# A graph network on one core: first tables in overlapped chunks, a two-way maximum scan on 34 partitions, and reordered node stages

## The edit

Three parts. In `node_tables` x comes in 14 chunks, PE turns it straight from the loaded tile, ACT takes the turned tile, k/v and xT have two buffers, the loops are written out and PE turns step i+1 before the products of step i; weights, node_vec and the edge lists are loaded from ACT's queue. In `attention` the forward and the backward maximum are one scan over 34 partitions (rows 0 and 1 forward, 32 and 33 over the reversed order); ACT writes the reversed scores into PSUM and turns the backward maxima round again, PE turns both back, DVE takes the lesser of the two differences; the sums have two PSUM buffers while psT and psQ have one each; the order of the bodies on PE, ACT and DVE changes; the edge pass stores a second, reversed list of breaks. In `node_stage` the small loads move from SP's queue to ACT's, ahead of everything else, doubling moves from POOL to ACT, and the mid stage gets two buffers for hT, a PSUM tile for each gate and its own order.

```diff
 # find_breaks
-            return nc.vector.tensor_scalar(node_now, node_now, NEG, None, ALU.mult)
+            us.then(nc.vector.tensor_scalar(node_now, node_now, NEG, None, ALU.mult))
+            now, back = (t.rearrange("p (u k) -> p u k", k=4 * P) for t in (node_now, node_before))
+            us.then(nc.vector.tensor_copy(back[:, :, 1:4 * P], now[:, :, 4 * P - 1:0:-1]))
+            return nc.vector.memset(back[:, :, 0:1], NEG)
 # attention, ACT
+        def turned_scores(q, r):
+            act.wait_ge(score_turned, q + 1)
+            nc.scalar.copy(psS[BACK:ROWS, 0:RUN], psS[0:HEADS, RUN - 1::-1]).then_inc(score_back, 1)
+        def turned_maxima(q, r):
+            act.wait_ge(scanned, q + 1)
+            used(act, m_ready, q - 1)
+            nc.scalar.copy(fore[r % 2][:], best[r % 2][BACK:ROWS, RUN - 1::-1]).then_inc(fore_ready, 1)
...
-            nc.scalar.activation(faded[r % 2][:], fade_slot, ACT.Exp)
+            nc.scalar.activation(faded[r % 2][:], fade_slot, ACT.Relu, scale=-1.0).then_inc(fade_cut, 1)
             nc.scalar.activation(w[...], dd[r % 2][:], ACT.Exp).then_inc(ex_ready, 1)
+            act.wait_ge(fade_cut, q + 1)
+            nc.scalar.activation(faded[r % 2][:], faded[r % 2][:], ACT.Exp, scale=-1.0).then_inc(fade_ready, 1)
...
             if live(q + 2):
                 turned_hot(q + 2, (r + 2) % 8)
+            if live(q - 1):
+                turned_scores(q - 1, (r - 1) % 8)
             if live(q - 2):
                 weights(q - 2, (r - 2) % 8)
+            if live(q - 1):
+                turned_maxima(q - 1, (r - 1) % 8)
 # attention, PE
         def turn_back(q, r):
-            pe.wait_ge(scanned, q + 1)
+            pe.wait_ge(fore_ready, q + 1)
...
+            nc.tensor.matmul(m_slot[:, 0, :], b[0:HEADS, 0:P], c["ident"][0:HEADS, 0:HEADS], start=True, stop=True)
+            for j in range(1, 4):
+                nc.tensor.transpose(m_slot[:, j, :], b[0:HEADS, j * P:(j + 1) * P], c["ident"][0:HEADS, 0:HEADS])
             for j in range(4):
-                nc.tensor.matmul(m_slot[:, j, :], top_[r % 2][:, j * P:(j + 1) * P], c["ident"][0:HEADS, 0:HEADS], start=True, stop=True)
-            nc.tensor.matmul(fade_slot, fade[r % 2][:], c["ident"][0:HEADS, 0:HEADS], start=True, stop=True).then_inc(m_ready, 1)
+                nc.tensor.transpose(m_back[:, j, :], f[:, j * P:(j + 1) * P], c["ident"][0:HEADS, 0:HEADS])
+            nc.tensor.matmul(fade_slot, carry[r % 2][:], c["ident"][0:HEADS, 0:HEADS], start=True, stop=False)
+            nc.tensor.matmul(fade_slot, f[:, 0:1], minus[:], start=False, stop=True).then_inc(m_ready, 1)
...
         def body(q, r, k):
             if live(q + 1):
                 query(q + 1, (r + 1) % 8)
-            if live(q - 1):
-                turn_back(q - 1, (r - 1) % 8)
             if live(q):
                 turn_scores(q, r)
             if live(q - 2):
                 sum_up(q - 2, (r - 2) % 8)
+            if live(q - 1):
+                turn_back(q - 1, (r - 1) % 8)
             if live(q + 3):
                 turn_hot(q + 3, (r + 3) % 8)
 # attention, DVE
-            nc.vector.tensor_tensor_scan(now[:], cut[r % 2][:, 0:RUN], psS[0:HEADS, 0:RUN], last[:, RUN - 1:RUN], ALU.add, ALU.max).then_inc(prefix_ready, 1)
-            dve.wait_ge(prefix_ready, q + 1)
-            nc.vector.tensor_tensor_scan(top_[r % 2][:, RUN - 1::-1], cut[r % 2][:, RUN:0:-1], now[:, RUN - 1::-1], NEG, ALU.add, ALU.max).then_inc(top_ready, 1)
-            dve.wait_ge(top_ready, q + 1)
-            nc.vector.scalar_tensor_tensor(fade[r % 2][:], cut[r % 2][:, 0:1], last[:, RUN - 1:RUN], top_[r % 2][:, 0:1], ALU.add, ALU.subtract).then_inc(scanned, 1)
+            nc.vector.tensor_tensor(carry[r % 2][:], cut[r % 2][0:HEADS, 0:1], last[0:HEADS, RUN - 1:RUN], ALU.add)
+            dve.wait_ge(score_back, q + 1)
+            nc.vector.tensor_tensor_scan(now[:], cut[r % 2][:], psS[0:ROWS, 0:RUN], last[:, RUN - 1:RUN], ALU.add, ALU.max).then_inc(scanned, 1)
...
+            nc.vector.tensor_tensor(gap[:], score[r % 4][:], m_back, ALU.subtract).then_inc(gap_ready, 1)
+            nc.vector.tensor_tensor(dd[r % 2][:], dd[r % 2][:], gap[:], ALU.min).then_inc(dd_ready, 1)
 # node_tables, PE
-                m = nc.tensor.transpose(psT[:, j * D:(j + 1) * D], xs[:, j, :], c["ident"][:])
+                m = nc.tensor.transpose(psT[:, j * D:(j + 1) * D], xall[:, i * SB + j, :], c["ident"][:])
...
+        for i in range(NSTEP):
+            if i + 1 < NSTEP:
+                turn(i + 1)
             pe.wait_ge(xT_ready, i + 1)
-            wait_used(pe, kv_ready, i)
-            wait_used(pe, q_ready, i)
             for k in range(3):
+                wait_used(pe, taken[k], i)
```

More of the change, by code:

```diff
@@ L224, in node_tables @@
     nv = sb("nv", [P, NB, 1])
-    xs = sb("xs", [P, SB, D])
-    xT = sb("xT", [P, SB, D])
-    kv = sb("kv", [P, SB, KV])
+    xT = [sb(f"xT{k}", [P, SB * D]) for k in range(2)]
+    kv = [sb(f"kv{k}", [P, SB, KV]) for k in range(2)]
     none = sb("none", [P, KV])
@@ L230, in node_tables, with span, x_count @@
     ps = [st.enter_context(nc.psum_tensor(f"n_ps{k}", [P, 1024], F32)) for k in range(3)]
[L231 to L235, removed]
+    zeroed, small, padded, edges_in, none_stored = sem("zeroed"), sem("small"), sem("padded"), sem("edges_in"), sem("none_stored")
+    x_in = [sem(f"x_in{k}") for k in range(2)]
+    nv_in, bias_ready = sem("nv_in"), sem("bias_ready")
+    turned, xT_ready, nv_ready = sem("turned"), sem("xT_ready"), sem("nv_ready")
+    product = [sem(f"product{k}") for k in range(3)]
+    taken = [sem(f"taken{k}") for k in range(3)]
+    kv_stored = [sem(f"kv_stored{k}") for k in range(2)]
     block = st.enter_context(nc.Block())
+    def span(i):
+        return slice(i * SB, (i + 1) * SB)
+    def x_count(i):
+        return 16 * (i // 2 + 1) + (16 if i == NSTEP - 1 else 0)
     @block.sync
@@ L240, in _ @@
         sp.wait_ge(zeroed, 1)
[L241 to L245, removed]
-        sp.wait_ge(padded, 4)
[L247 to L251, removed]
+        for i in range(NSTEP):
+            n = SB - (i == NSTEP - 1)
+            if i >= 2:
+                sp.wait_ge(x_in[i % 2], x_count(i - 2))
+            sp.dma_start(xall[:, i * SB:i * SB + n, :], a["x"][i * SB * P:(i * SB + n) * P, :].rearrange("(b p) d -> p b d", p=P)).then_inc(x_in[i % 2], 16)
+            if n < SB:
+                sp.dma_start(xall[0:REST, FULL, :], a["x"][FULL * P:N, :]).then_inc(x_in[i % 2], 16)
+        sp.wait_ge(padded, 4)
         sp.dma_start(kvtab[NB * P:(NB + 1) * P, :], none[:]).then_inc(none_stored, 16)
         kvt = kvtab[0:NB * P, :].rearrange("(b p) d -> p b d", p=P)
[L254 to L257, removed]
+        for i in range(NSTEP):
+            sp.wait_ge(nv_ready, i + 1)
+            sp.wait_ge(taken[1], i + 1)
+            sp.wait_ge(taken[2], i + 1)
+            sp.dma_start(kvt[:, span(i), :], kv[i % 2][:]).then_inc(kv_stored[i % 2], 16)
+        for k in range(2):
+            sp.wait_ge(kv_stored[k], 16 * (NSTEP // 2))
         sp.wait_ge(none_stored, 16)
@@ L271, in _ @@
     def _(act):
[L273 to L281, removed]
+        for k, n in enumerate("qkv"):
+            act.dma_start(w[:, k, :], a[f"L0_gnn_W{n}"]).then_inc(small, 16)
+            act.dma_start(bias[:, k, :], a[f"L0_gnn_b{n}"].rearrange("(o d) -> o d", o=1).broadcast_to([P, D])).then_inc(small, 16)
@@ L283, in _ @@
+        for i in range(NSTEP):
+            act.wait_ge(turned, i + 1)
+            if i >= 2:
+                act.wait_ge(product[2], i - 1)
+            nc.scalar.copy(xT[i % 2][:], psT[:, 0:SB * D]).then_inc(xT_ready, 1)
+            if i == 0:
+                act.wait_ge(nv_in, 32)
+            if i >= 2:
+                act.wait_ge(kv_stored[i % 2], 16 * (i // 2))
+            nc.scalar.copy(kv[i % 2][:, :, 2 * D:KV], nv[:, span(i), :]).then_inc(nv_ready, 1)
     @block.tensor
     def _(pe):
-        pe.wait_ge(small, 96)
@@ L287, in turn @@
         def turn(i):
-            pe.wait_ge(xs_ready, i + 1)
+            pe.wait_ge(x_in[i % 2], x_count(i))
             wait_used(pe, xT_ready, i)
             for j in range(SB):
-                m = nc.tensor.transpose(psT[:, j * D:(j + 1) * D], xs[:, j, :], c["ident"][:])
+                m = nc.tensor.transpose(psT[:, j * D:(j + 1) * D], xall[:, i * SB + j, :], c["ident"][:])
             m.then_inc(turned, 1)
+        turn(0)
+        pe.wait_ge(small, 96)
+        for i in range(NSTEP):
+            if i + 1 < NSTEP:
+                turn(i + 1)
@@ L307, in _, with view, bb @@
         dve.wait_ge(bias_ready, 1)
[L309 to L328, removed]
+        def view(k):
+            return ps[k][:, 0:SB * D].rearrange("p (b d) -> p b d", d=D)
+        def bb(k):
+            return bias[:, k, :].unsqueeze(1).broadcast_to([P, SB, D])
+        for i in range(NSTEP):
+            dve.wait_ge(product[0], i + 1)
```

(122 more changed lines are left out.)

196 lines of the change are left out of this document (101 added, 95 removed).

## The program it belongs to

```python
# attention: x (12500,128), edges sorted by dst, 2 heads of 64 channels
edge_attr = concat([cos((last_update[src] - t) * time_w + time_b), msg])      # 96 wide
e = edge_attr @ We
q, k, v = x @ Wq + bq, x @ Wk + bk, x @ Wv + bv
alpha = sum(q[dst] * (k[src] + e), channels) / sqrt(64)
m = segment_max(alpha, dst)
ex = exp(alpha - m[dst])
out = segment_sum((v[src] + e) * ex / segment_sum(ex, dst)[dst], dst)
x = layernorm(x + out + x @ Wskip + bskip)
# two layers of
a1 = leaky(h[row] @ nb_w + nb_b); a2 = leaky(h[col] @ self_w + self_b)
mask = sigmoid(concat([a1, a2]) @ att_w + att_b)
h = relu(segment_sum(mask * (h @ gcn_w)[col], row) + gcn_b); total += h
# result: layernorm(x + total)
```

## Where the time went without the edit

| what | value |
|---|---|
| median of 3 runs | 10550.13 us (10549.6 to 10564.12) |
| the profiled execution, its time beside its span | 10551.08 us, span 10549.3 us |
| busy: PE, DVE, ACT, POOL | 5743.7, 7617.0, 2892.4, 6990.2 us |
| first tables: first transpose, end of the issue of the last store | 39.5 us, 205.7 us |
| window 2500 to 5400 us (within attention): PE, DVE, ACT, POOL busy | 2373.69, 2562.34, 1369.69, 1797.41 us of 2900 |
| granted clock of PE in that window | 0.76 |
| attention's gathers, issue and idle | 1842.8 us busy, 1145.6 us idle (window 2400 to 5400 us) |
| one attention step on DVE, between two steps' k times q products | 3501.70 to 3508.41 us, 6.71 us |
| attn node stage: PE busy, window 5560 to 5580 | 17.67 us of 20, clock 1.00 |
| mid node stage: PE busy, window 8060 to 8080 | 17.25 us of 20, clock 0.83 |

### Its profile

The page is one execution under the profiler, slowest core; times in us unless marked ns, Lnnn a source line. Parts: engine busy times, 40 slices in busy tenths (PEclk is TensorE's granted clock), DMA queues, the critical chain, the costliest instruction groups (busy, mean ns, idle before and its releaser), DMA issues. The chain is left out here.

```text
span 10549.3 us, 145017 instructions
## 1 busy us (share of the span) xinstructions
PE 5743.7 (54%) x30188; PEld 5029.1 (48%) x30189; DVE 7617.0 (72%) x22769; ACT 2892.4 (27%) x9474; POOL 6990.2 (66%) x7002
## 2 busy tenths in 40 slices
PE   4444444446888888888866444444447344444442
PEld 4344434445777776777755333333334333333331
DVE  3787777777888888888877666666663566666666
ACT  0344434443444444444433111111112000000001
POOL 1777777776666666666633777777771777777773
PEclk7666666667777777777777555555556555555555
DMA  4777777773222222222231222222232222222224
GB/s 110 208 231 228 232 228 230 230 231 103 78 78 77 78 78 77 78 77 78 78 70 40 52 52 52 52 52 52 52 51 32 52 52 52 52 52 52 52 52 49
DMA packets 837099, 1010.79 MB, mean 96 GB/s; under 512 B 388714, under 2 KB 666694, under 8 KB 836569
## 3 DMA queue, kind: packets, MB, share of 16 engines
q0 software_dynamic: 276992, 682.58, 25.6%
q1 hardware_dynamic: 559527, 323.30, 10.6%
q10 hardware_dynamic: 434, 3.15, 0.1%
HBM read 755.94 MB, written 252.59 MB: 96 GB/s over the span
## 5 line engine op out<-in xcount | busy, mean ns | idle before, releaser
L1515 POOL DMA_INDIRECT c_g<-ltab,c_rec x3520 | 3381.0, 961 | 1155.8 <-issue 881.4
L1548 PE MATMUL c_psA<-c_g,c_hot 128*128 128x128 f32 x7040 | 1821.9, 440 | 2706.9 <-DVE c_hot L1593 2706.9
L1548 PEld LDWEIGHTS c_psA<-c_g,c_hot 128*128 128x128 f32 x7040 | 1567.1, 328 | 2961.3 <-DVE acc L1590 2894.0
L976 POOL DMA_INDIRECT a_g<-kvtab,a_row x1760 | 1852.0, 1052 | 1150.9 <-ACT a_row L984 712.4
L525 POOL DMA_INDIRECT acc<-kvtab,ks x1664 | 1690.3, 1016 | 506.9 <-issue 500.2
L1568 DVE SCALAR_TENSOR_TENSOR c_junk<-iota,c_rec,regA 128x128 f32<-128x128 f32 x3520 | 1029.9, 348 | 1093.5 <-DMA c_g<-ltab,c_rec 1093.5
L1590 DVE TENSOR_TENSOR acc<-acc,c_psA 128x128 f32 x3520 | 987.4, 281 | 531.9 <-issue 501.7
L1523 ACT COPY c_rec<-records 128x8 f32 (+1 forms) x880 | 173.0, 197 | 4000.5 <-DVE c_hot L1593 3988.9
L1593 DVE TENSOR_SCALAR c_hot<-iota,c_rec,c_gate 128x128 f32<-128x128 f32 x3520 | 1226.4, 350 | 0.0
L597 PE MATMUL e_psT<-ident,e_rec 128*96 128x128 f32 x1664 | 383.6, 392 | 972.7 <-ACT e_rec L548 956.8
L1007 ACT ACTIVATE a_wv<-a_g,a_wv 128x64 f32<-128x64 f32 x3520 | 881.3, 332 | 0.0
(11 more groups left out here) (211 smaller groups left out, 8759.5 us busy)
## 6 DMA issues: line engine op xcount, KB each, us to landing
kvtab<-acc SPq DMA_DIRECT2D x416, 512.0 KB
c_g<-ltab,c_rec POOLq DMA_INDIRECT x3520
e_rec<-in_edge_attr SPq DMA_DIRECT2D x103, 512.0 KB
a_g<-kvtab,a_row POOLq DMA_INDIRECT x1760
acc<-kvtab,ks POOLq DMA_INDIRECT x1664
ltab<-s_trow SPq DMA_DIRECT2D x28, 451.5 KB, 3.9
kvtab<-n_kv SPq DMA_DIRECT2D x14, 899.5 KB
a_cut<-breaks SPq DMA_DIRECT2D x440, 4.0 KB
```

The source lines that it names most:

```text
L976: nc.gpsimd.indirect_dma_start(out=g[r][:, j, :], out_offset=None, in_=kvtab2, in_offset=bass.IndirectOffsetOnAxis(row[r][:, j:j + 1].bitc ...
L1515: nc.gpsimd.indirect_dma_start(out=g[r][:, j, :], out_offset=None, in_=ltab, in_offset=bass.IndirectOffsetOnAxis(rec[r][:, j, 0:1].bitcast ...
L1548: m = nc.tensor.matmul(psA[r][:, j * D:(j + 1) * D], hot[r % 2][:, j, :], g[r][:, j, 0:D], start=True, stop=True)
```

## Timing with the edit

The edit saved 1.8% of the run time.

| | median, us | runs | profiled span, us | mean granted clock |
|---|---|---|---|---|
| before | 10549.86 | 4 | 10549.3 | 0.624 |
| after | 10354.23 | 4 | 10354.6 | 0.665 |

The ratio is 0.9815, with a 95% interval of 0.9803 to 0.9827: 196 us faster. The forecast was 10870 us.

What follows compares the result with a forecast made beforehand. The prediction took a closed ring over ACT and PE, not DVE, to bound attention's steps: 10550 before, +435 for attention, -115 for first tables, node stages and the rest together, gave 10870 us, range 10400 to 11100.

Steps and rivals of the forecast that it cites:

- DVE stops setting the step: Attention: one scan of 1212 ns leaves DVE, three small operations return, so DVE alone needs about 5.6 us a step.
- A ring over ACT and PE sets it: Attention: a closed chain of waits over ACT and PE, before about 6.0 us and hidden under DVE, now sets the step.
- The ring's length: Attention: about 6.9 us at 2.4 GHz throughout; 7.7 taken against 6.71 before, over 440 steps +435 us.
- The sum is 8.2 us: Attention step: mean busy times of sums, both turns, two copies, weights and small activations, added up at mixed clock levels.
- The strongest rival named: Attention: PE idles less and keeps the high clock, turn_back is cheaper; step 6.3 us, -180, total 10255; chance of faster 0.28.
- First tables: First tables: become bound by PE, 14 steps of about 7.6 instead of 11.5 us, -55 us.
- Node stages: Attn node stage: small loads first, some 35 us go; the reordered stages may give 30 more.

## Afterwards

### Why the prediction was wrong

The forecast was 10870 us: attention was to take 435 us more, its 440 steps 7.7 us each instead of 6.71, and the rest 115 us less. Measured were 10354.23 us.

**The main cause.** The change made the kernel faster because of its outer parts: new first tables, 56 us when put in alone, and new node stages, 144 us alone. Its large inner part, the attention with one scan instead of two, brought nothing: alone it gives 1.0014 times the time before (1.0004 to 1.0024). The prediction priced that part at +435 us; cut out of the traces of both kernels, attention takes 3010.3 us before and 3029.4 after, +19. This term alone turns 10870 into 10454 us, and the rest is gain that was not seen.

**DVE stops setting the step: right.** DVE was 88% busy over a 2600 us window of attention and is 70% busy now; one scan of 1272 ns replaces two of 1258 and 1212. DVE's work in a step was put too high, at 5.6 us; it is 4.8 (0.70 x 6.84). Attention still takes 3029.4 us instead of 3010.3, because another bound came at almost the same height.

**A ring over ACT and PE sets it: right.** ACT forms the weights; PE sums the weighted values, turns the maxima back (turn_back) and turns the next one-hot (turn_hot); ACT copies the turned one-hot (hotT), copies the reversed scores and forms the next weights. At the high clock the pieces follow each other without a gap. The proof is a kernel with turn_hot moved ahead of turn_back, and some matmuls repeated so that the clock stays high: its steps average 5.85 us, and those of a kernel with the unexchanged order at the same clock 6.43.

**The ring's length: wrong, and twice.** The step that failed is the sum of the ring's pieces, "The sum is 8.2 us", from which the forecast took 7.7. Measured were 6.84 us on average. First, the pieces were too long. At the high clock the ring is 6.41 us, not the 6.9 that the prediction gave for it, because busy times of PE are not links of a chain. From start to start, at the high clock, the sums took 1.09 us (1.93 in the sum), turn_back 0.91 (1.6) and turn_hot with its hand-over 0.69 (0.94). The means mixed both clock levels, a matmul's busy time reaches into the next one's start (the sums are busy for 1.16 us, and the next matmul starts after 1.09), and turn_back was scaled up by its count of passes. Second, the clock was taken too low. The means carry the mixture of the kernel before (0.76), and the forecast came down from 8.2 only to 7.7, without a reason for that value; the clock turned out at 0.90. Of the 439 steps 347 average 6.43 us and 92 average 8.36, those whose matmuls ran at the low clock, and together they give 6.84.

A third, smaller error lies in the base. The 6.71 us of a step before were read from one step; the mean over all was 6.80. Of the 416 us by which the term was off (435 against 19), about 378 are the step after (440 x (7.7 - 6.84)) and about 40 the step before (440 x (6.80 - 6.71)).

**What the clock is worth here was shown directly.** Executing the four query matmuls of each step twice, pure extra work, raised the clock in attention from 0.90 to 1.00 and took 171 us off (10183.47 against 10354.23). And with turn_hot ahead of turn_back but without extra work the clock fell to 0.75 and the time stayed at 10351.65 us: the shorter ring was paid for in full by slower matmuls. TensorE goes between two levels, 1.2 and 2.4 GHz. Windows of the kernel before (length, busy us of PE, PE's weight loads, DVE, ACT and POOL, granted clock, DMA share, GB/s):

```profile
3515.00:3520.00 5.00, 2.69 (x22) 2.54 (x22) 4.70 (x9) 1.43 (x7) 3.76 (x4) 0.99 0.34 101
3520.00:3525.00 5.00, 5.00 (x27) 4.69 (x27) 4.50 (x9) 2.05 (x10) 2.87 (x3) 0.50 0.26 80
```

At 0.99 PE was busy for only 2.69 of 5.00 us, and then the clock fell; at 0.50 it was busy for the whole 5.00 us, and then the clock rose (0.82 from 3525 to 3530 us). The Trainium skill, TensorE: Matmul & The Clock Gate, in "A second HAM failure mode: psum-queue depth-cycling", describes that short idle gaps between groups of matmuls make the clock oscillate. This case agrees: PE idles 1.65 and 0.62 us in a step of 6.41 after the change, at a clock of 0.90. In the two kernels with repeated matmuls the gaps are 0.75 and 0.62, and 0.71 and 0.55 us, and the clock is 1.00.

**The strongest rival named** was a step of 6.3 us, -180 us, because PE idles less and so the clock stays high and because turn_back is cheaper; with the other parts it gave 10255 us. Its total lies nearer to the measured time than the forecast does, but not for its reason, and in that it was lucky: attention did not gain. Two of its conditions came in, the clock at 0.90 and turn_back at 0.91 us instead of 1.6. PE did not idle less: it was busy 69% of the window after and 82% before. Why the new order holds the clock better than the old one is not settled. Extra matmuls raised it, and an exchange of two calls with the same instructions lowered it from 0.90 to 0.75, so it is not the amount of work alone, but what rule joins the gaps, their places and the clock was not tested.

**First tables: the time right, in part by luck.** Forecast -55 us, as 14 steps of 7.6 us instead of 11.5; measured 56 with the new tables alone and 64 in this stage of the whole change. That PE becomes the bound was right: it is busy 77.59 us of 80 there, at clock 1.00, where it was busy 48.90 at 0.79. But a step is 5.45 us (scaled q at 94.08, 99.54 and 104.99 us), which would have given about 85 us over 14 steps. The loop begins late: ACT first issues the loads of the edge lists, so its first copy starts at 61.36 us, where the first turned tile was copied at 41.38 us before. From the timeline after:

```profile
62.41 1.73 PE L308 MATMUL n_psT<-ident,acc 128*128 128x128 f32 x7 [51.78 <-ACT n_xT L295]
```

The shorter step is worth about 30 us more than was forecast, and the later start takes 20 of them back. No run moved these loads, so what could be had there is not measured.

**Node stages: undersized.** Forecast -65 us, measured -91 in the stages. The attn stage gave 29 us (forecast 35): its first matmul comes 25 us earlier, with the loads out of its way, and its step stayed at 13.6 us. The mid stage gave 62 (forecast 30). With two hT buffers and two PSUM tiles for the gates a step fell from 13.65 to 8.96 us, of which the clock is a large part: about as many matmuls were busy 105 us at clock 0.97 and 142 at 0.75.

**Not seen at all: 58 us in loops that were not touched.** The edge pass and both convolutions each lost some 19 us, because the median gather that POOL issues became 11 ns shorter: 957 to 946 ns in the edge pass, 955 to 944 in the convolutions, 1664 + 3520 of them. With only the doubling of h moved from POOL to ACT in the kernel before, the time fell by 61 us and the gathers went to the same 946 and 944 ns. So 14 tensor_tensor instructions on POOL in the middle of the program, with the waits that went with them, lengthened all gathers, those before them too. Whether it is the instructions or their waits, and by what way, stays open.

### What to carry to other kernels

When work is taken off the engine that sets a step, draw the waits of the new order as a graph and add up each closed ring by starts, not by busy times: here a ring over two engines that were each far from full (PE 69%, ACT 66% busy) came out at the old step. Sum the ring at both clock levels, and treat the clock as a result of the order, not as a constant; on a path where PE idles a little in each step, useless matmuls in the gap can be cheaper than the gap. Where an engine's issue rate carries long stages, look at what else is in its program, not only at what runs beside it. And take the step before as a mean over many steps, as the step after will be measured.

### What the runs showed of the hardware

- Extra TensorE work made the kernel faster: 16 instead of 8 matmul passes for the query in each step of attention, clock 0.90 to 1.00, 10354.23 to 10183.47 us. With a better order and 12 passes it was 9934.9 us.
- The same instructions in another order on PE changed the granted clock over 2600 us from 0.90 to 0.75.
- A scan over 34 partitions takes 1272 ns, one over 2 partitions 1258 ns, both of 512 elements.
- With 14 tensor_tensor instructions and their waits in one stage of POOL's program each of its indirect DMAs was 11 ns longer (median 955 against 944 ns, and 957 against 946), also those executed more than 3000 us before that stage.
